# Attention denominators once per head, with the inverse spread over a head's columns by TensorE

### Which function is being tuned?

```python
# x: (4, 1024, 128); HEADS, HEAD_DIM, FEAT = 16, 8, 32
q_proj = _elu1(einsum('bhnd,hdf->bhnf', q, proj_matrix))
k_proj = _elu1(einsum('bhnd,hdf->bhnf', k, proj_matrix))
kv = einsum('bhnf,bhnd->bhfd', k_proj, v)
attn = einsum('bhnf,bhfd->bhnd', q_proj, kv)
z = 1.0 / (einsum('bhnf,bhf->bhn', q_proj, k_proj.sum(axis=2)) + 1e-08)
attn = attn * z[..., None]
out = attn.transpose(0, 2, 1, 3).reshape(b, n, d) @ w_out + b_out
# x1 = layernorm(x + out); scores = x1 @ wr + br; expert = argmax(scores)
# out = layernorm(x1 + gelu(x1 @ w1[expert] + b1[expert]) @ w2[expert] + b2[expert])
```

### What does the change do?

Before, each denominator is computed in all eight columns of its head, so that `den_bank` is 128 columns on the partitions by 512 tokens. After, it has one row for each head. The four tiles of tokens lie in four strips of 32 partitions, 128 columns wide. ScalarE's logarithm and exponential and VectorE's two correcting operations work on 128x128. TensorE then multiplies this by a matrix of zeros and ones (`spread`), once for each tile, which puts the inverse into all columns of its head; ScalarE copies the 128x512 result to `den_over`, and VectorE multiplies the numerators by it. GpSimd prepares `spread` and two masks in place of one.

```diff
-        den_inv = sb("den_inv", [P, 2, 512])
-        newton = sb("newton", [P, 512])
+        den_inv = sb("den_inv", [P, 2, P])
+        newton = sb("newton", [P, P])
+        spread = sb("spread", [P, GT, P])
+        den_over = sb("den_over", [P, 512])
...
+            g_.memset(spread[:, :, :], 1.0).then_inc(zeroed, 1)
...
-            g_.affine_select(out=block_mask[:, :], in_=block_mask[:, :], compare_op=ALU.is_ge, fill=0.0, base=0,
-                             pattern=[[0, 2 * C], [-F, HC], [0, HD]], channel_multiplier=1).then_inc(zeroed, 1)
-            pool.wait_ge(zeroed, 8)
+            g_.affine_select(out=block_mask[:, 0:D], in_=block_mask[:, 0:D], compare_op=ALU.is_ge, fill=0.0, base=0,
+                             pattern=[[0, C], [-F, HC], [0, HD]], channel_multiplier=1).then_inc(zeroed, 1)
+            g_.affine_select(out=block_mask[:, D:2 * D], in_=block_mask[:, D:2 * D], compare_op=ALU.is_ge, fill=0.0, base=0,
+                             pattern=[[P, C], [0, 2], [-F, H]], channel_multiplier=1).then_inc(zeroed, 1)
+            g_.affine_select(out=spread[:, :, :], in_=spread[:, :, :], compare_op=ALU.is_equal, fill=0.0, base=0,
+                             pattern=[[-CD, GT], [-1, H], [0, HD]], channel_multiplier=1).then_inc(zeroed, 1)
+            pool.wait_ge(zeroed, 11)
...
             (the second select of block_mask is split in the same way)
...
 def attend(g):                                   # TensorE
-                for a in range(2):
-                    for k in range(C):
-                        heads = slice(k * CD, (k + 1) * CD)
-                        at = (b * 2 + a) * D + k * CD
-                        last = mm((den_bank, num_bank)[a == 0][heads, :], kv_diag[:, at:at + CD], qfeat[:, g % 2, k, :],
-                                  start=True, stop=True, skip_group_check=True)
+                for k in range(C):
+                    heads = slice(k * CD, (k + 1) * CD)
+                    at = b * 2 * D + k * CD
+                    mm(num_bank[heads, :], kv_diag[:, at:at + CD], qfeat[:, g % 2, k, :],
+                       start=True, stop=True, skip_group_check=True)
+                for k in range(C):
+                    at = (b * 2 + 1) * D + k * CD
+                    for i in range(GT):
+                        last = mm(den_bank[i * CD:(i + 1) * CD, 0:P], kv_diag[:, at:at + CD], qfeat[:, g % 2, k, i * P:(i + 1) * P],
+                                  start=(k == 0), stop=(k == C - 1), skip_group_check=True)
                 last.then_inc(attn_pre, 1)
+            def spread_inverse(g):
+                pe.wait_ge(rden_ready, g + 1)
+                for i in range(GT):
+                    last = mm(den_bank[:, i * P:(i + 1) * P], spread[:, i, :], newton[:, :], start=True, stop=True)
+                last.then_inc(den_spread, 1)
...
 def group_step(s):                               # TensorE: q_chunk 0, 1, then
+                if 0 <= s - 2 < G:
+                    spread_inverse(s - 2)
                 if 0 <= s - 3 < G:
                     ranks(s - 3)
...
             ranks(G - 3)                         # TensorE's drain
+            spread_inverse(G - 2)
             attend(G - 1)
             project(G - 2)
             tile_step(-2)
+            spread_inverse(G - 1)
             project(G - 1)
...
 def inverse(g):                                  # ScalarE
-                a_.activation(den_inv[:, g % 2, :], den_bank[:, :], ACT.Ln, bias=den_eps[:, :]).then_inc(log_ready, 1)
+                a_.activation(den_inv[:, g % 2, :], den_bank[:, 0:P], ACT.Ln, bias=den_eps[:, :]).then_inc(log_ready, 1)
...
+            def keep_spread(g):
+                act.wait_ge(den_spread, g + 1)
+                reach(act, attnT_ready, g)
+                a_.copy(den_over[:, :], den_bank[:, :]).then_inc(over_ready, 1)
...
 def group_step(s):                               # ScalarE: exp_q 0, 1, then
+                if 0 <= s - 2 < G:
+                    keep_spread(s - 2)
...
+            keep_spread(G - 2)                   # ScalarE's drain
             inverse(G - 1)
+            keep_spread(G - 1)
             layer_norm(G - 2)
...
-            def normalise_attn(g):               # VectorE
+            def inverse_of_den(g):
                 dve.wait_ge(inv_ready, g + 1)
-                v.scalar_tensor_tensor(newton[:, :], den_bank[:, :], DEN_EPS, den_inv[:, g % 2, :],
+                reach(dve, den_spread, g)
+                v.scalar_tensor_tensor(newton[:, :], den_bank[:, 0:P], DEN_EPS, den_inv[:, g % 2, :],
                                        ALU.add, ALU.mult).then_inc(newton_ready, 1)
                 dve.wait_ge(newton_ready, g + 1)
                 v.scalar_tensor_tensor(newton[:, :], newton[:, :], 2.0, den_inv[:, g % 2, :],
                                        ALU.subtract, ALU.mult).then_inc(rden_ready, 1)
-                dve.wait_ge(rden_ready, g + 1)
+
+            def normalise_attn(g):
+                dve.wait_ge(over_ready, g + 1)
                 reach(dve, out_pre, g - 1)
-                v.scalar_tensor_tensor(attnT[:, g % 2, :], num_bank[:, :], -1.0, newton[:, :],
+                v.scalar_tensor_tensor(attnT[:, g % 2, :], num_bank[:, :], -1.0, den_over[:, :],
                                        ALU.mult, ALU.mult).then_inc(attnT_ready, 1)
...
 def group_step(s):                               # VectorE
                 if 0 <= s - 2 < G:
-                    normalise_attn(s - 2)
+                    inverse_of_den(s - 2)
                 if s < G:
                     q_features(s, 0)
                     q_features(s, 1)
+                if 0 <= s - 2 < G:
+                    normalise_attn(s - 2)
+                if s < G:
                     q_features(s, 2)
...
+            inverse_of_den(G - 2)                # VectorE's drain
             normalise_attn(G - 2)
             first_tables()
             residual(G - 2)
+            inverse_of_den(G - 1)
+            rows(G - 3)
             normalise_attn(G - 1)
-            rows(G - 3)
```

More of the change, by code:

```diff
@@ L229, in build @@
         rden_ready = sem("rden_ready")
+        den_spread = sem("den_spread")
+        over_ready = sem("over_ready")
         attnT_ready = sem("attnT_ready")
@@ L402, in _ @@
             g_.memset(tiles_end[:, :], 0.0)
-            pool.wait_ge(zeroed, 6)
+            pool.wait_ge(zeroed, 7)
             g_.affine_select(out=ident[:, :], in_=ident[:, :], compare_op=ALU.is_equal, fill=0.0, base=0,
@@ L410, in _ @@
                              pattern=[[-HD, H]], channel_multiplier=1).then_inc(zeroed, 1)
-            g_.affine_select(out=block_mask[:, :], in_=block_mask[:, :], compare_op=ALU.is_ge, fill=0.0, base=0,
-                             pattern=[[0, 2 * C], [-F, HC], [0, HD]], channel_multiplier=1).then_inc(zeroed, 1)
-            pool.wait_ge(zeroed, 8)
+            g_.affine_select(out=block_mask[:, 0:D], in_=block_mask[:, 0:D], compare_op=ALU.is_ge, fill=0.0, base=0,
[5 more added lines that the diff above has]
+            pool.wait_ge(zeroed, 11)
             g_.affine_select(out=head_mask[:, :], in_=head_mask[:, :], compare_op=ALU.is_ge, fill=0.0, base=HD - 1,
                              pattern=[[HD, H]], channel_multiplier=-1)
-            g_.affine_select(out=block_mask[:, :], in_=block_mask[:, :], compare_op=ALU.is_ge, fill=0.0, base=F - 1,
-                             pattern=[[0, 2 * C], [F, HC], [0, HD]], channel_multiplier=-1)
+            g_.affine_select(out=block_mask[:, 0:D], in_=block_mask[:, 0:D], compare_op=ALU.is_ge, fill=0.0, base=F - 1,
+                             pattern=[[0, C], [F, HC], [0, HD]], channel_multiplier=-1)
+            g_.affine_select(out=block_mask[:, D:2 * D], in_=block_mask[:, D:2 * D], compare_op=ALU.is_ge, fill=0.0, base=F - 1,
+                             pattern=[[-P, C], [0, 2], [F, H]], channel_multiplier=-1)
             g_.iota(expert_no[:, :], pattern=[[1, E]], base=0, channel_multiplier=0, allow_small_or_imprecise_dtypes=True)
```

### What does the profiler show before the change?

The page is one execution under the profiler, slowest core; times in us unless marked ns, Lnnn a source line. Parts: engine busy times, 40 slices in busy tenths (PEclk is TensorE's granted clock), DMA queues, the critical chain, the costliest instruction groups (busy, mean ns, idle before and its releaser), DMA issues.

```text
span 250.0 us, 6230 instructions
## 1 busy us (share of the span) xinstructions
PE 199.1 (80%) x1781; PEld 160.7 (64%) x1781; DVE 169.7 (68%) x627; ACT 142.7 (57%) x382; POOL 115.5 (46%) x156
## 2 busy tenths in 40 slices
PE   0688999999899878877982938999399999999500
PEld 0467988888654443443550427999299999999500
DVE  0356666676645989999999496665777777777710
ACT  2257887888756477468184226776146766776300
POOL 8222222212100015566466135877467767767760
PEclk9999999999999999999799577999979999999965
DMA  5999999997700000110010166553276787775000
GB/s 140 252 412 414 412 414 408 408 403 219 209 0 3 0 1 12 35 43 22 23 43 22 46 204 190 185 169 98 38 225 208 215 216 211 206 198 133 33 6 0
DMA packets 28417, 40.46 MB, mean 162 GB/s; under 512 B 3497, under 2 KB 18126, under 8 KB 28384
## 3 DMA queue, kind: packets, MB, share of 16 engines
q1 hardware_dynamic: 26112, 35.80, 44.5%
q0 software_dynamic: 2272, 4.27, 4.9%
HBM read 17.95 MB, written 22.56 MB: 162 GB/s over the span
## 4 chain that ended last, share of the span: by engine, by line
POOL 28%; issue 27%; PE 27%; DVE 7%; DVEq 2%; SPq 1%; DMA 1%; ACT 1%; POOLq 0%
PE pair L291 15%; POOL sorted_rows L461 12%; POOL out_dram L481 8%; PE bank L565 7%; POOL rstd L477 5%; POOL rstd L444 3%; DVEq L283 2%; DVE y L1084 2%; PE bank L540 2%; PE pair L528 1%; DMA bout_col<-in_L_attn_b_out_dram 1%; PE pair L593 1%; PE pair L574 1%; DVE kfeat L873 1%; DVE qfeat L894 1%
## 5 line engine op out<-in xcount | busy, mean ns | idle before, releaser
L811 ACT ACTIVATE qfeat<-pair,w_sb 128x128 f32<-128x128 f32 x156 | 44.8, 369 | 23.1 <-PE pair L664 22.4
L481 POOL DMA_INDIRECT out_dram<-y,xs x39 | 39.5, 1012 | 20.3 <-DVE y L1084 13.9
L664 PE MATMUL pair<-xsT,w_slot 128*128 128x128 f32 x312 | 43.4, 285 | 0.0
L664 PEld LDWEIGHTS pair<-xsT,w_slot 128*128 128x128 f32 x312 | 40.2, 201 | 0.0
L461 POOL DMA_INDIRECT sorted_rows<-x,dest x32 | 32.6, 1020 | 10.5 <-issue 8.7
L291 PE MATMUL pair<-wkv_part,xT_all 128*128 128x256 f32 x192 | 32.8, 319 | 0.1
L291 PE MATMUL pair<-xT_all,wq_part 128*128 128x512 f32 x96 | 32.5, 465 | 0.0
L677 PE MATMUL pair<-w_sb,qfeat 128*128 x232 | 31.6, 280 | 1.1 <-DVE yx L1066 0.7
L763 ACT ACTIVATE qexp<-pair,minus_one 128x512 f32<-128x512 f32 x32 | 21.0, 681 | 17.3 <-PE pair L291 17.3
L291 PEld LDWEIGHTS pair<-wkv_part,xT_all 128*128 128x128 f32 x192 | 28.5, 188 | 2.6 <-issue 2.5
L677 PEld LDWEIGHTS pair<-w_sb,qfeat 128*128 128x128 f32 x232 | 29.0, 196 | 1.5 <-issue 1.4
(11 more groups left out here) (147 smaller groups left out, 365.5 us busy)
## 6 DMA issues: line engine op xcount, KB each, us to landing
sorted_rows<-pad_rows SPq DMA_DIRECT2D x11, 1584.0 KB, 23.3
w_slot<-in_L_ffn_w_dram SPq DMA_DIRECT2D x39, 256.0 KB, 3.1
xs<-sorted_rows SPq DMA_DIRECT2D x39, 66.0 KB, 2.3
x_all<-in_L_attn_x_dram SPq DMA_DIRECT2D x8, 256.0 KB, 4.2
w_sb<-in_L_ffn_w_dram SPq DMA_DIRECT2D x4, 512.0 KB, 13.9
out_dram<-y,xs POOLq DMA_INDIRECT x39, 3.1
w_sb<-in_L_ffn_b_dram SPq DMA_DIRECT2D x1, 512.0 KB, 6.9
sorted_rows<-x,dest POOLq DMA_INDIRECT x32, 2.5
```

The lines of the kernel that those rows point to most:

```text
L481: g_.indirect_dma_start(out=out_rows, out_offset=bass.IndirectOffsetOnAxis(ap=xs[:, t % XS, D:D + 1].bitcast(I32), axis=0), in_=y[:, t % N ...
L664: last = mm(h_bank[t % 2][:, k * P:(k + 1) * P], w1_slot[:, t % WB, k * P:(k + 1) * P], xsT[:, t % 2, :], start=True, stop=True)
L811: a_.activation(hT[:, t % 2, k * P:(k + 1) * P], h_bank[t % 2][:, k * P:(k + 1) * P], ACT.Gelu, bias=w2_sb[:, bass.ds(w_at[t] + (FF + D + ...
```

### What were the times without the change?

| what | before |
|---|---|
| median of 3 runs (lowest to highest) | 252.76 us (251.43 to 252.85) |
| profiled execution: time, span | 251.71 us, 250.0 us |
| busy: PE, DVE, ACT, POOL | 199.1, 169.7, 142.7, 115.5 us |
| mean granted TensorE clock, share of full | 0.937 |

### What happened to the run time?

Slower: a run takes 2.3% more time than it did.

| what | before | after |
|---|---|---|
| median of 10 runs (lowest to highest) | 252.67 us (251.43 to 252.94) | 257.89 us (257.26 to 259.48) |
| ratio to before, 95% interval | | 1.023 (1.0202 to 1.0257) |
| profiled execution: time, span | 251.71, 250.0 us | 258.38, 256.6 us |
| mean granted TensorE clock | 0.937 | 0.936 |

The account below looks back on a forecast made before the run. It took VectorE, busy 23.55 of 25 us, to bound a second-loop step of about 9 us. 252.8 + 2 (loop) + 1.3 (start) + 3 (drain) gave about 259 us, range 254.5 to 265.

Parts of the forecast that it names:

- That VectorE's saving would not arrive: Second loop: two operations at a quarter of their columns save VectorE 0.9 us a step, 5.5 over six, but other waits intervene.
- What would eat it: Second loop: VectorE waits for the first exponential; the inverse goes round TensorE and ScalarE; the third query chunk moves back.
- a wait for the first exponential: Second loop: VectorE's correction runs beside ScalarE's layer norm tail, so VectorE then waits about 0.4 us for the first exponential.
- the round trip: Second loop: four more float32 products on TensorE, about 1.0 us, and a 512-column ScalarE copy, 0.64 us, before the third exponential.
- a later third chunk: Second loop: TensorE's third query chunk moves back by 1.0 us.
- The loop's term, +0.3 us a step and +2 us in all: Second loop: projection and residual come 0.2 to 0.5 us later, taken as +0.3 us a step, +2 us in all.
- TensorE has room, and the short products overlap: Second loop: TensorE, busy 19.52 of 25 us, has room for the spread; the denominators' 16 short products overlap over strips.
- The start, +1.3 us: Start: added select and memset take GpSimd about 1.8 us, with some 0.5 us in hand before TensorE's start, so +1.3 us.
- The drain, +3 us: Drain: bare chain; last group's spread and copy less shorter corrections, plus a partly hidden detour before, add about 3 us.
- The case held against it: Whole kernel: round trip hides behind two query features, VectorE's 5.5 us are kept, 250.5 us; no chance of its own given.

### Why was the prediction right, and where its terms were off?

The forecast was slower, 259 us with a range of 254.5 to 265; 257.89 us were measured. The main cause of the slowdown is a new round trip on the path: the corrected inverse goes from VectorE to TensorE (1.16 us to spread it), on to ScalarE (0.59 us to copy it) and back, each stage waiting for the one before, in a loop whose steps depend on each other, and twice more in the drain. With VectorE's waits for the copy taken away (the denominator left out of the result), TensorE's third query chunk put ahead of the spread and the mask made later, but all added work still done, the kernel took 252.17 us, a ratio of 1.0027 (0.9997 to 1.0057) to before, where the change has 1.023.

- **That VectorE's saving would not arrive: right.** The correction got 0.80 us a step shorter, where 0.9 had been estimated from the size of the operations, and VectorE's busy time fell by 2.23 us in four steps. Its idle time in these steps of the second loop rose by 4.6 us. The Trainium skill, page "Perfetto Trace Analysis", section "Identifying the Most-Contended Engine", says to take the engine of highest occupancy and optimize it first. Here that engine was VectorE, busy 34.56 of 36.13 us, its work was cut to 32.33, and the four steps took 38.52: the measurement decides. The next section of that page, "Optimization Strategy", goes on to ask which semaphore each gap waits for; in this trace the listed waits after the cut were for the copy (1.9 us) and the third exponential (1.8 us).
- **What would eat it: right in two places, wrong in one.** Expected were a wait for the first exponential (0.4 us), the round trip, and a later third chunk. The second and the third came true: VectorE waited 0.47 us a step for the copy and 0.45 us for the third exponential. The first was only about 0.1 us: in one step of the changed kernel the correction ended at 111.77 us and the next feature started at 111.88.
- **The loop's term, +0.3 us a step and +2 us in all: too small.** A steady step went from 8.94 to 9.56 us, +0.62, and group 0 to group 5 lost 3.0 us. The failed part is the end of the chain: the residual was to come "0.2 to 0.5 us later", taken at 0.3, and from shift to residual it was 5.58 us before and 6.19 after, +0.61. The pieces were sized a little low: the spread took 1.16 us for the 1.0 reckoned, the copy 0.59 for 0.64, and the correction saved 0.80 for 0.9. Two chains end there within 0.15 us of each other, one over the copy and the multiplication, one over the third chunk. With no wait for the copy a step took 9.33 us, with only the third chunk put ahead of the spread 9.56, with both 9.01.
- **TensorE has room, and the short products overlap: right.** In the loop TensorE did 32.47 us of work in four steps, and did the same work in 36.31 us once the wait and the chunk's place were changed. The 16 denominators of 128 columns took as long as the four of 512 columns did (1.06 us in 32 records, 1.04 in 8), and less than the spread's 8 records of 128 columns over the whole array (1.16 us): they overlapped. By the Trainium skill, page "TensorEngine Tiling (Array Packing)", section "Tiling Modes", tiles of the array run their weight loads and products in parallel; these durations on four strips of 32 columns agree with that.
- **The start, +1.3 us: close.** GpSimd's added masks made TensorE start 1.20 us later, and 1.7 us had been lost by group 0. With the mask for the spread made after the start, TensorE started 1.11 us earlier, group 0 came 1.50 us earlier and the span was 1.1 us shorter; the time, 256.89 us, is by itself not clear of noise from the changed kernel's.
- **The drain, +3 us: too large by 1, and not what its terms give.** The terms were a spread of 1 to 2 us and a copy of 0.7 less savings of 0.9 and 0.8: 0 to 1 us for the last group, and with a like detour of the group before at most 2. The 3 us of the sum do not follow from them. The drain cost 2.0 us, at like clocks of 0.68 and 0.70. From the correction to what waited for its values took 2.28 and 2.23 us before, 3.31 and 3.87 after, 2.7 us more in all; 0.7 us came back after the last projection: VectorE ended its routing 1.65 us after that projection started, 2.24 before, and took the residual 2.59 us after it, 3.28 before. ScalarE's shorter logarithm and exponential, counted as 0.8 us of relief, bought nothing: the last group's were done at 147.64 us, and VectorE came to the correction at 151.11, behind the residual and the statistics of the group before.

So the mechanism and the direction were right, and that the sum came within 1.1 us of the measured time is in part luck: the loop was 1 us too low and the drain 1 us too high. The case held against it, a round trip hidden behind two features with VectorE's 5.5 us kept (250.5 us), did not come: VectorE still waited 0.47 us a step for the copy behind them. In the two profiled executions the sum of the parts is 1.7 + 3.0 + 2.0 - 0.1 = 6.6 us; the medians differ by 5.2 us, and which part is smaller in the other runs no trace shows.

Why a step remains at 9.0 us, not below the 8.94 of before, once the copy's wait is gone and the chunk comes first, is suggested by the trace of that kernel (groups 0 to 5 without the wait, the third chunk ahead of the spread):

```profile
113.33 1.19 PE L642 MATMUL pair<-wout_sb,attnT 128*128 128x136 f32 x8 [0.73 <-DVE attnT L951]
...
113.73 0.69 DVE L933 SCALAR_TENSOR_TENSOR qfeat<-pair,qexp 128x512 f32<-128x512 f32 x1 [0.46 <-ACT qexp L793]
...
114.56 0.69 DVE L959 TENSOR_TENSOR res<-pair,x_all 128x512 f32<-128x512 f32 x1
```

The third feature waits 0.46 us for its exponential, but it ends at 114.42, and the projection ends last, at 114.52. The projection started when the multiplication was done, and the multiplication now stands behind two features in VectorE's order, where it followed the correction directly before. From the end of the correction to the residual it took 3.29 us there and 2.44 in the kernel before the change, which uses up the 0.80 us that the correction saves. So the new order of VectorE's work, which gives the round trip time behind two features, seems to have a price of its own. No run moved the multiplication alone, and the two ends lie 0.1 us apart, so this is read from the trace and not shown by an experiment.

### What carries over to other kernels?

An engine that is busy 96% of a pipelined step, as VectorE was here, is not by that alone the thing to relieve: before work is cut from it, follow the value that the cut produces, with the durations of the engines that it now visits, up to the instruction that closes the step. When a detour is added, look also at what it pushes back in the queues of the engines it passes; a second chain of nearly the same length hides both, and freeing either alone shows little (0.23 and 0.00 us of a 9.56 us step here, 0.55 together). Constants that a late stage needs belong behind the signal that releases the first (TensorE started 1.11 us earlier so, though the time alone did not establish the gain).

### What did the runs show of the hardware?

The length of otherwise equal stretches went with the granted clock of TensorE, by more than some edits moved them. The drain with its waits for the copy in place was timed in five kernels, with the same work in it: 23.95 us at a granted clock of 0.64 (no wait for the copy in the loop), 22.84 to 22.97 at 0.70 (the changed kernel, the one with the mask made later, the one with the third chunk first) and 21.00 at 0.84 (no wait in the loop and the third chunk first). In it TensorE waits between short bursts. The eight passes of the last spread took 1.72 us in the changed kernel, at a granted clock of 0.61 in that stretch, and those of the spread before it 1.17 us at 1.00. Two of the three kernels with the third chunk first had a clock of 0.87 from 12 to 25 us, where all the others had 1.00; they reached group 0 1.29 and 0.60 us later than the changed kernel, and no edit of theirs touches what TensorE does in that stretch. What set it off was not found.
